# Four-batch Mamba, expert and attention kernel: all of the attention products in tiles of 32 columns, the value burst in two halves

### Which function is being tuned?

```
q, k, v: [4, 16 heads, 1024, 8]
scores = einsum('bhqd,bhkd->bhqk', q, k) * scale
attn = softmax(scores + rel_bias[q - k + 1023], axis=-1)
out = einsum('bhqk,bhkd->bhqd', attn, v)
return out @ w_out + b_out          # kept in float32
```

### What does the change do?

Every score product and every weight product is issued as four products of 32 stationary columns, each with the same moving operand and each into its own 32 partitions of the same bank. The burst is issued as two halves, 256 of the 512 queries each. A step's order was: burst, weight, weight, three score products, weight, the fourth score product, weight. It becomes, twice: half a burst, weight, a score pair, weight. Only the last product of each group signals. The transposes stay as they are.

```diff
@@ -58,6 +58,10 @@
 EARLY_PAIRS = 11
 TURN_AT, SHIFT_AT = 2, 6
 OUTPUTS_AT, EVAC_SHIFT_AT = 5, 11
+COLS = 32
+COL_GROUPS = P // COLS
+PV_PARTS = 2
+PV_COLS = HALF // PV_PARTS
 VROW = VSTEP * (HEADS - 1) + 32
 PROB_SETS = 4
 BURST_LAG = 2
@@ -814,7 +818,10 @@
                 if kh == 0 and n % 2 == 0 and i == 0:
                     pe.wait_ge(rows_back[n // 2], 2 * 16 * (b + 1))
                 q0 = (n % 2) * HALF + (i % HT) * P
-                mm(bank(b0 + kh), AQ[0:SCORE_ROWS, head, q0:q0 + P], BK[0:SCORE_ROWS, head, half(kh)]).then_inc(S.s_psum, 1)
+                for c in range(COL_GROUPS):
+                    last = mm(bank(b0 + kh)[COLS * c:COLS * c + COLS], AQ[0:SCORE_ROWS, head, q0 + COLS * c:q0 + COLS * c + COLS],
+                              BK[0:SCORE_ROWS, head, half(kh)])
+                last.then_inc(S.s_psum, 1)
 
             def score_pair(pair):
                 if pair == 0:
@@ -927,22 +934,29 @@
                     pe.wait_ge(S.shift_back, 16 * N + 16)
                 if unit >= 2:
                     pe.wait_ge(S.p_ready, unit - 1)
-                mm(bank(STB + unit % 2), BK[:, head, kt * P:(kt + 1) * P], AQ[:, head, half(N % 2)]).then_inc(S.st_psum, 1)
-
-            def pv_burst(step):
+                for c in range(COL_GROUPS):
+                    k0 = kt * P + COLS * c
+                    last = mm(bank(STB + unit % 2)[COLS * c:COLS * c + COLS], BK[:, head, k0:k0 + COLS], AQ[:, head, half(N % 2)])
+                last.then_inc(S.st_psum, 1)
+
+            def pv_burst(step, part):
 
                 N, kt = step // NT, step % NT
                 b, n = N // HALVES, N % HALVES
-                if kt == 0 and n == 0:
-                    pe.wait_ge(v_back[b % 2], 16 * (b // 2) + 16)
-                if kt == 0:
-                    pe.wait_ge(S.tbank_free, tbank_turns[0])
-                pe.wait_ge(S.p_ready, QUAD * step + QUAD)
+                if part == 0:
+                    if kt == 0 and n == 0:
+                        pe.wait_ge(v_back[b % 2], 16 * (b // 2) + 16)
+                    if kt == 0:
+                        pe.wait_ge(S.tbank_free, tbank_turns[0])
+                    pe.wait_ge(S.p_ready, QUAD * step + QUAD)
+                q0 = part * PV_COLS
                 for g in range(QUAD):
                     lo = VSTEP * (QUAD * (n // 2) + g)
-                    last = mm(bank(run_bank(N))[32 * g:32 * g + 32, :], v_now[:, b % 2, kt, lo:lo + 32],
-                              prob[:, QUAD * (kt % PROB_SETS) + g, :], kt == 0, kt == NT - 1)
-                last.then_inc(S.pv_done, 1)
+                    last = nc.tensor.matmul(bank(run_bank(N))[COLS * g:COLS * g + COLS, q0:q0 + PV_COLS], v_now[:, b % 2, kt, lo:lo + COLS],
+                                            prob[:, QUAD * (kt % PROB_SETS) + g, q0:q0 + PV_COLS],
+                                            start=kt == 0 and part == 0, stop=kt == NT - 1, skip_group_check=True)
+                if part == PV_PARTS - 1:
+                    last.then_inc(S.pv_done, 1)
 
             def pv_transpose(N):
                 pe.wait_ge(S.pv_evac, N + 1)
@@ -1006,26 +1020,22 @@
                 N, kt = step // NT, step % NT
                 b, n = N // HALVES, N % HALVES
                 unit, pair = QUAD * step, 16 + LEAD + 2 * step
-                if step >= BURST_LAG:
-                    pv_burst(step - BURST_LAG)
-                weight_matmul(unit)
-                weight_matmul(unit + 1)
-                if kt == SHIFT_AT and N < B * HALVES - 1:
-                    shift_transpose(N + 1)
-                if b >= 1:
-                    after_attention(b - 1, n, kt)
-                if pair < 16 * HALVES * B:
-                    score_matmul(pair, 0)
-                    score_matmul(pair, 1)
-                    score_matmul(pair + 1, 0)
-                weight_matmul(unit + 2)
-                if pair < 16 * HALVES * B:
-                    score_matmul(pair + 1, 1)
-                weight_matmul(unit + 3)
+                for part in range(PV_PARTS):
+                    if step >= BURST_LAG:
+                        pv_burst(step - BURST_LAG, part)
+                    weight_matmul(unit + 2 * part)
+                    if part == 0 and kt == SHIFT_AT and N < B * HALVES - 1:
+                        shift_transpose(N + 1)
+                    if part == 0 and b >= 1:
+                        after_attention(b - 1, n, kt)
+                    if pair < 16 * HALVES * B:
+                        score_pair(pair + part)
+                    weight_matmul(unit + 2 * part + 1)
                 if kt == TURN_AT and N > 0:
                     pv_transpose(N - 1)
             for step in range(NT * HALVES * B - BURST_LAG, NT * HALVES * B):
-                pv_burst(step)
+                for part in range(PV_PARTS):
+                    pv_burst(step, part)
             pv_transpose(HALVES * B - 1)
 
             pe.wait_ge(S.s_max, 16 * HALVES * B)
```

### Where does the old version spend its time?

One profiled execution on the slowest core, in us unless ns is written; L12 is line 12 of the kernel. 1 busy time (PEld: TensorE's weight loads), 2 busy tenths in 40 slices (PEclk: granted clock), 3 DMA queues, 4 the chain that ended last, 5 costly groups with the idle time before them and its releaser, 6 DMA issues.

```text
span 1493.8 us, 20205 instructions
## 1 busy us (share of the span) xinstructions
PE 1360.7 (91%) x6944; PEld 568.4 (38%) x6944; DVE 1094.7 (73%) x2228; ACT 858.6 (57%) x1746; POOL 275.5 (18%) x409
## 2 busy tenths in 40 slices
PE   6999898898879779999999999999999999984886
PEld 3556445455545322222233232333322333212452
DVE  6776896777775887888888888888888887813023
ACT  5564264435413226777777777777777777771142
POOL 2212121121112030000001102302005020062362
PEclk9999999999899989999999999999999999996899
DMA  4080001100209221110011101110111000000135
GB/s 131 1 213 15 1 1 57 62 1 1 104 1 170 104 104 38 23 22 19 5 23 41 23 1 30 44 41 2 23 23 44 2 2 1 2 11 22 45 101 178
DMA packets 47367, 64.53 MB, mean 43 GB/s; under 512 B 9726, under 2 KB 34881, under 8 KB 45426
## 3 DMA queue, kind: packets, MB, share of 16 engines
q1 hardware_dynamic: 44194, 59.00, 15.2%
q0 software_dynamic: 3072, 4.25, 0.9%
HBM read 33.24 MB, written 32.03 MB: 44 GB/s over the span
## 4 chain that ended last, share of the span: by engine, by line
PE 60%; DVE 8%; issue 3%; ACT 2%; POOL 1%; DMA 0%; DVEq 0%; ACTq 0%; POOLq 0%
PE ps L587 58%; DVE smax L2023 3%; DVE x L1968 2%; PE ps L580 2%; ACT space L1390 1%; POOL expert_in L1582 1%; DVE st L1732 1%; ACT space L1411 0%; PE ps L918 0%; DVE x_all L1750 0%; PE ps L1050 0%; ACT space L1432 0%; DMA expert_in<-space,slot 0%; DVE mv L1737 0%; DMA space<-expert_in 0%
## 5 line engine op out<-in xcount | busy, mean ns | idle before, releaser
L587 PE MATMUL ps<-space 128*32 128x512 f32 (+5 forms) x4608 | 849.1, 477 | 38.9 <-DVE space L1874 12.2
L2023 DVE TENSOR_REDUCE smax<-ps 128x1 f32<-128x1024 f32 x512 | 605.1, 1220 | 115.3 <-PE ps L587 109.2
L1390 ACT ACTIVATE space<-ps 128x512 f32<-128x512 f32 x1024 | 555.3, 594 | 211.5 <-PE ps L587 210.9
L587 PEld LDWEIGHTS ps<-space 128*32 128x32 f32 (+5 forms) x4608 | 248.8, 110 | 620.7 <-ACT space L1390 328.7
L1483 POOL TENSOR_SCALAR eps_sum<-mv 128x4 f32<-128x4 f32 x32 | 7.3, 229 | 623.4 <-DVEq L1739 622.9
L1248 ACT ACTIVATE btok<-ps 128x128 f32<-128x128 f32 x32 | 8.9, 278 | 124.3 <-issue 102.4
L587 PE MATMUL ps<-ones,ident 128*128 128x512 bf16 x228 | 60.7, 428 | 17.4 <-POOLq L1586 12.3
L1968 DVE SCALAR_TENSOR_TENSOR x<-ps,gsel,x 128x128 f32<-128x128 f32 x256 | 69.1, 343 | 7.0 <-PE ps L587 6.6
L587 PE MATMUL ps<-w_exp,xnT 128*128 128x512 f32 x128 | 62.2, 609 | 12.1 <-DVE x L1968 12.1
L1833 DVE SCALAR_TENSOR_TENSOR space<-space,conv_w 128x512 f32<-128x512 f32 x96 | 71.2, 750 | 2.3
L1582 POOL DMA_INDIRECT expert_in<-space,slot x64 | 62.9, 983 | 37.5 <-issue 19.3
(11 more groups left out here) (242 smaller groups left out, 1398.4 us busy)
## 6 DMA issues: line engine op xcount, KB each, us to landing
q_rows<-space SPq DMA_DIRECT2D x24, 256.0 KB, 2.4
k_rows<-space SPq DMA_DIRECT2D x24, 256.0 KB, 3.0
space<-k_rows SPq DMA_DIRECT2D x16, 384.0 KB, 5.3
space<-q_rows SPq DMA_DIRECT2D x16, 384.0 KB, 6.8
expert_out<-x_all SPq DMA_DIRECT2D x2, 2048.0 KB, 18.6
space<-expert_out SPq DMA_DIRECT2D x4, 1024.0 KB, 8.7
v_rows<-space SPq DMA_DIRECT2D x4, 668.0 KB, 3.5
space<-v_rows SPq DMA_DIRECT2D x4, 668.0 KB, 6.5
```

Of the source, the lines that this page charges most:

```text
L587: return nc.tensor.matmul(out, lhsT, rhs, start=first, stop=last)
L1390: nc.scalar.activation(prob[:, QUAD * (step % PROB_SETS) + unit % QUAD, :], bank(STB + unit % 2), ACT.Exp)\
L2023: v.tensor_reduce(smax[:, N % 2, i:i + 1], ps[:, b0:b0 + 2, :].rearrange("p k n -> p (k n)"), AX.X, ALU.max).then_inc(S.s_max, 1)
```

### How fast was the old version?

| what | value |
|---|---|
| time, median of 3 runs | 1500.91 us (1500.03 to 1504.53) |
| span of the profiled execution | 1493.8 us |
| PE busy | 1360.7 us (91%), 6944 matmuls |
| DVE busy | 1094.7 us (73%) |
| ACT busy | 858.6 us (57%) |
| exponential, 128x512 (ACT) | 1024 of 594 ns |
| row maximum, 128x1024 (DVE) | 512 of 1220 ns |
| chain that ended last | PE 60%, DVE 8% |
| bytes moved by instruction queues | 0.92 + 0.37 MB |

### Did it help?

Change in run time: -3.0%.

The changed kernel takes 1453.42 us (median of 4 runs, 1448.29 to 1453.62) against 1501.75 us for the kernel before in the same comparison: ratio 0.9695, 95% interval 0.965 to 0.9739. The profiled execution spans 1451.8 us against 1493.8.

The account below looks back on a forecast made before the run. TensorE was taken to set the attention loop's pace at 3.06 us a step. Saving 0.15 us from tiling switches and 0.06 from closer bf16 products, 0.21 x 256 = 54 us, gave 1447 us, range 1408 to 1515.

Parts of the forecast that it names:

- Main cause: Attention loop: the array empties at two column-tiling changes a step around the burst; one tiling removes them, saving 0.15 us a step.
- The size of a trip: Around the burst in each attention-loop step: about 0.15 us lost to the two tiling changes, read from gaps in the records.
- Closer bf16 products: Score and weight products in the attention loop, about 0.24 us apart, would follow more closely: perhaps 0.06 us a step.
- The even spacing: Attention loop: the change spaces the weight products evenly, which suits ScalarE; no size was given.
- that every step would keep its gain: Attention loop: 0.21 us a step gained in all 256 steps, 54 us.
- named as an exception: Attention loop: both tiling changes of a step go, except around the few transposes; no size was given.
- VectorE harmless until 0.45 us a step were gained: Attention loop: VectorE, the next limit at 2.58 us a step, caps the gain near 0.45 us a step.
- The way to be slower: Attention loop issue: 48 load and matmul pairs a step instead of 16; at 66 ns each, 3.17 us a step, about 1529 us.

### Why was the prediction right, and where its terms were off?

**Main cause, and it was named.** The kernel went from 1501.75 to 1453.42 us because TensorE no longer changes into the 32-column tiling and out of it (a trip, below) in every step of the attention loop. The forecast of 1447 us (1408 to 1515) rested on that. In the first of the four batches, where nothing else is mixed into the loop, a step went from 2.886 to 2.608 us. Shown by dose: with one of the changed kernel's eight score and weight products a step back at full width, the step took 2.847 us and the kernel 1492.89 us, 0.9975 of the kernel before, which took 1495.79 us in that comparison; with all eight back at full width and the new order kept, which makes two trips a step, they took 3.09 us and 1535.92 us. Nothing but the width of the products was changed in these two.

The Trainium skill states in TensorEngine Tiling (Array Packing), under Key Properties, that changing the tiling mode drains TensorE, while different tiles run in parallel. The traces here agree: 0.20 and 0.24 us for one trip in and out, and four narrow products in the time of one wide one.

**The size of a trip was put too low.** The prediction took 0.15 us from gaps around the burst. One trip measured 0.20 us (from one a step to two) and 0.24 us (from none to one). The gaps showed only part of it. With one wide product a step, the four products with the wide one among them took 0.97 us instead of 0.87 and the half burst behind them 0.57 instead of 0.43.

**Closer bf16 products: the term was about right, by a reading that was not.** It had 0.24 us between wide products, read in windows of 40 ns just behind a burst, and 0.06 us a step for their coming closer. Taking a burst of 0.87 us and a trip of 0.24 off the old step of 2.886 leaves 1.78 us for eight wide products, 0.222 each, against 0.87 / 4 = 0.217 for four tiles, so 0.04 us a step; with a trip of 0.20 it is 0.227 each and 0.07 us a step. So the 0.24 a product held part of what is the trip's. A wide product can't be timed apart from its trips here, and the split of 2.886 - 2.608 = 0.278 us into 0.20 to 0.24 and 0.07 to 0.04 is as good as it gets.

**The even spacing had no term, and it keeps 0.06 us of that.** With everything in tiles but the old order and whole bursts, the step was 2.67 us and the kernel 1464.01 us, 0.9779 of the kernel before against 0.9695 for the full change. A weight load waited for an exponential 28 times in 22 us there, against twice in the changed kernel.

**The step that failed: that every step would keep its gain.** The sum was 0.21 x 256 = 54 us. Measured was 0.278 us a step where nothing interferes, 71 us for all. Two losses come off. The first is in every block of 8 steps. The transposes were named as an exception, but with no term. Beyond its 8 steps a block of the first batch took 0.64 us before and 0.91 after, and 0.27 x 32 is about 9 us. In the traces this is about the sum of three things: 0.29 us for the trip that the four full-width transposes of the outputs now make, 0.13 for an exponential behind ScalarE's copy, and 0.12 less for the shift's transpose, which has 32 columns and no longer stands among wide products. The second loss is in the three later batches, where transposes, projections and routing of the batch before are mixed in. What their blocks took beyond undisturbed ones, their excess, rose from 20.5 to 40.0 us. An undersized gain and a missing loss offset each other; it is luck that 54 forecast and 48 measured lie close.

**Where those 19.5 us went.** The prediction held VectorE harmless until 0.45 us a step were gained, as if a limit acted only when reached. With the row maxima halved, and so VectorE busy 56% instead of 93% of an undisturbed block, 10.9 of the 40.0 us came back and the kernel took 1435.16 us; 3.2 of them are waits for the shift. With ScalarE's copies of turned rows (0.60 us each, in front of an exponential that TensorE waits for) cut to an eighth, about 4 us came back. TensorE's waits for the shift, which goes through memory, are 3.8 us, all behind stores of 2.4 to 3.5 us instead of the usual 1.4; with the shift half a step earlier they were gone and the blocks took 2.3 us less. The shares overlap. None of these cuts was made in the kernel before, so they are shares of the 40.0 and not surely of the 19.5; in the slower step of the new order at full width, 3.09 us, the excess was 15.3, so part of the 20.5 may have been want of slack too. Not isolated are the 24 groups of full-width products in the three batches, which now make trips of their own: around one, 0.22 + 0.59 + 0.77 us stand where the tiles alone take 0.87 and the four transposes took 0.44 before, 0.27 more. 24 x 0.27, some 6 us, is my estimate for them.

**The way to be slower didn't come.** The risk was issue: 48 pairs of a load and a matmul a step instead of 16. The undisturbed step takes them in 2.608 us, 54 ns a pair, in pieces that repeat to 0.01 us with the loads underneath, and four narrow products take no longer than one wide one. At 66 ns a pair the kernel would have been slower. How near 54 ns is to a limit of issue isn't shown.

**What of the 48 us isn't explained.** The profiles' spans differ by 42.0 us, 1493.8 against 1451.8. Each block's shift is stored to memory once and loaded back. From the first of these stores to the last, 31 blocks, they give 757.47 us before and 716.04 after, 41.4 less. The loop began 8.3 us later in the changed kernel's profile (566.2 against 557.9) and the part behind the last store was 8.9 us shorter. The late start isn't the change's: four of the other kernels have the changed kernel's code ahead of the loop and began it at 557.3, 558.2, 565.8 and 567.8 us. It moves single times by about ten microseconds, which is why loop blocks and not medians carry the small differences above. Of the 8.9 us some 2.8 are ten more steps of 0.278, by my estimate; a kernel with the same code there took 4.4 us more than the changed one, so the rest may be spread.

### What carries over to other kernels?

Where TensorE is the limit and a loop mixes tilings, count the trips per step and price each at 0.2 to 0.3 us. A full-width product cut into four column tiles with the same moving operand cost no extra stream time here, so the whole loop could go into the narrowest tiling, and one wide product left in it undid nearly all of the gain. When the main engine gets faster by a tenth, add a loss for the stretches with extra work: here their excess doubled with the others at 89 and 93%, before either reached 100%. Check each round trip through memory against the new step length, by its slow cases and not only by the usual one.

### What did the runs show of the hardware?

- Loads run ahead under one tiling and stop at a change of it. In the changed kernel's undisturbed steps a group of loads follows the one before within 0.1 us, beneath the products; with one wide product a step, the loads stood idle 0.42 us before that product's load and 0.23 us behind it. The trace puts the 0.42 down to an exponential, but the tiles in the same place had no such wait, and the load came as the narrow products before it ended. The Trainium skill describes in TensorE: Matmul & The Clock Gate, under The mechanism, that TensorE pulls loads ahead of running matmuls where row groups don't conflict or the background buffer is the target; the trace agrees that loads run ahead within a tiling, and shows them stop where the tiling changes.
- A burst in two halves of 256 columns takes the same time as a whole one when nothing changes tiling around it (2 x 0.43 against 0.86 us), though its weights are loaded twice.
- The instruction queue moved 1.97 MB instead of 0.92 for 36589 instructions instead of 20205, and no wait in the loop names it; TensorE's products waited for issue once there, 0.6 us.
- The same store of 8 KB took 1.4 us in most blocks and up to 3.48 us in seven of the changed kernel's 32, from its issue to that of the load behind it.
